# Embedding tower: ids spread by TensorE for the first two pairs, early tables in two steps, copies of products divided

### What does this kernel compute?

```python
e = stack([tbl_f[ids[:, f]] for f in range(26)], axis=1)      # (2048, 26, 128)
v = concatenate([dense[:, None, :], e], axis=1)               # 27 vectors per sample
inter = einsum('bnd,bmd->bnm', v, v)[:, rows, cols]           # upper triangle, 351 pairs
h = concatenate([dense, inter, dense], axis=1)                # (2048, 607)
h = maximum(h @ W_top1 + b_top1, 0)                           # 512
h = maximum(h @ W_top2 + b_top2, 0)                           # 256
y = h @ W_top3
```

### Which lines change?

For the first two pairs, the ids are no longer broadcast by DMA: the two pairs' ids of ten features are loaded once as 10 partitions x 512 and converted; for each selection, TensorE multiplies them with a column of the identity, repeated 128 times, which puts one feature's ids on all partitions; ScalarE stores them as integers (`ids` steps). The first three tables, taken one at a time before, are now the first alone and the next two together, and the list's places for table conversions move forward. The order of SyncE's loads changes with it. For the whole run, VectorE's two copies of each half's products are divided: the second follows after the next `select` step, whose one-hot build comes in between (`copy_rest`). No arithmetic of the layers changes.

```diff
-SINGLES = [len(STEPS) + j for j in range(len(STEPS[0][0]))]
-STEPS += [([f], STEPS[0][1]) for f in STEPS[0][0]]
+FIRST_TABLE, NEXT_TABLES = len(STEPS), len(STEPS) + 1
+STEPS += [(STEPS[0][0][:1], STEPS[0][1]), (STEPS[0][0][1:], STEPS[0][1])]
 STEP_AT = [SELECTED.index(fs[0]) for fs, _ in STEPS]
 HALF_CHUNKS = STEPS[0][1] // 2
 WIDEST = max(len(fs) for fs, _ in STEPS)
 SPREAD_SLOTS = 2
 HOT_SLOTS = 3
-SELECTIONS = [(i, q) for q in SINGLES for i in (0, 1)]
-NSINGLE = len(SELECTIONS)
+SELECTIONS = [(0, FIRST_TABLE), (1, FIRST_TABLE), (0, NEXT_TABLES), (1, NEXT_TABLES)]
+NDIVIDED = len(SELECTIONS)
 SELECTIONS += [(0, 1), (1, 1), (0, 2), (0, 3), (1, 2), (1, 3)]
 STEP_ORDER = [0, 1, 3, 2]
 SELECTIONS += [(i, q) for i in range(2, PAIRS) for q in STEP_ORDER]
+SPREAD_BY_PE = len(SELECTIONS) - (PAIRS - 2) * len(STEP_ORDER)
 PLACES = SPREAD_SLOTS + 3
-PLACE_OF = [i for _ in SINGLES for i in (0, 1)] + [2, 3, 0, 4, 1, 0]
+PLACE_OF = [0, 1, 0, 1, 2, 3, 0, 4, 1, 0]
 PLACE_OF += [(u + 1) % SPREAD_SLOTS for u in range(len(PLACE_OF), len(SELECTIONS))]
-EARLY_IDS = NSINGLE + 2
 CHUNKS_BEFORE = [sum(STEPS[q][1] for _, q in SELECTIONS[:u]) for u in range(len(SELECTIONS) + 1)]
-NARROW = CHUNKS_BEFORE[NSINGLE]
+NARROW = CHUNKS_BEFORE[2]
...
 def place_before(u):
-    return max((v for v in range(u) if PLACE_OF[v] == PLACE_OF[u]), default=None)
+    return max((v for v in range(u) if PLACE_OF[v] == PLACE_OF[u] and u >= NDIVIDED), default=None)
 def use_of_place(u):
-    return sum(PLACE_OF[v] == PLACE_OF[u] and SELECTIONS[v][1] not in (SINGLES[0], SINGLES[-1]) for v in range(u + 1))
+    return PLACE_OF[SPREAD_BY_PE:u + 1].count(PLACE_OF[u])
 def splits_until(k, half=1):
     if number < NARROW:
         return number % THIRDS // WIDEST, number % WIDEST * COLS
-    return (number + 1) % HOT_SLOTS, 0
+    return (number - NARROW) % HOT_SLOTS, 0
 def builds_after(number):
...
     last = PAIRS - 1
-    out = [("lead", 0, HALF_CHUNKS), ("table_hi", 0, 0), ("table_lo", 0, 0), ("lead", HALF_CHUNKS, THIRDS),
-           ("table_hi", 0, 1), ("table_lo", 0, 1), ("table_hi", 1, 1)]
-    early = {at: [("table_hi", k, 1)] for at, k in ((12, 2), (22, 3), (32, 4), (42, 5), (50, 6), (54, 7), (58, 8), (62, 9))}
+    out = [("ids", 0), ("ids", 1), ("lead", 0, HALF_CHUNKS), ("table_hi", 0, 0), ("table_lo", 0, 0),
+           ("lead", HALF_CHUNKS, THIRDS), ("table_hi", 0, 1), ("table_lo", 0, 1), ("ids", 2), ("ids", 3)]
+    early = {at: [("table_hi", k, 1)]
+             for at, k in ((6, 1), (12, 2), (20, 3), (25, 4), (30, 5), (33, 6), (37, 7), (41, 8), (45, 9))}
     early.update({at: [("table_lo", k, 1)]
-                  for at, k in ((9, 1), (20, 2), (28, 3), (37, 4), (45, 5), (53, 6), (57, 7), (61, 8), (65, 9))})
-    for at, step in ((51, clump(0, 0)), (55, clump(0, 1)), (59, clump(0, 2)), (63, clump(0, 3))):
+                  for at, k in ((7, 1), (13, 2), (22, 3), (27, 4), (31, 5), (35, 6), (39, 7), (43, 8), (47, 9))})
+    for at, u in ((18, 4), (23, 5), (34, 6), (36, 7), (44, 8), (60, 9)):
+        early[at] = early.get(at, []) + [("ids", u)]
+    for at, step in ((34, clump(0, 0)), (38, clump(0, 1)), (42, clump(0, 2)), (46, clump(0, 3))):
         early[at] = early.get(at, []) + step
-    singles = [step for u in range(NSINGLE) for step in chunks_of(*SELECTIONS[u])]
-    out += weave(singles + chunks_of(0, 1) + chunks_of(1, 1) + chunks_of(0, 2) + chunks_of(0, 3), early) + [("w1",)]
+    divided = [step for u in range(NDIVIDED) for step in chunks_of(*SELECTIONS[u])]
+    out += weave(divided + chunks_of(0, 1) + chunks_of(1, 1) + chunks_of(0, 2) + chunks_of(0, 3), early) + [("w1",)]
     out += weave(chunks_of(1, 2) + chunks_of(1, 3), {1: clump(1, 0), 4: clump(1, 1), 7: clump(1, 2), 18: clump(1, 3)})
     for i in range(2, PAIRS):
         t = 2 * i
...
+def divide_copies(steps):
+    out, waiting = [], []
+    last_select = max(n for n, step in enumerate(steps) if step[0] == "select")
+    for n, step in enumerate(steps):
+        out.append(step)
+        if step[0] == "copy":
+            waiting.append(("copy_rest", *step[1:]))
+        if n >= last_select or step[0] == "select":
+            out += waiting
+            waiting = []
+    return out
+PLAN = divide_copies(plan())
...
+        ident_r = sb("ident_r", [P, NSEL], f32r)
+        ids_two_i = dense[0:NSEL, 1:3, :].bitcast(i32)
+        ids_two = packed_hi[0:NSEL, 0:2, :]
...
-                at = STEP_AT[SELECTIONS[u][1]] * COLS if u < NSINGLE else 0
+                at = STEP_AT[SELECTIONS[u][1]] * COLS if u < NDIVIDED else 0
...
-        def load_first_ids(engine, i):
-            engine.dma_start(spread[:, i, 0:COLS], ids_select[i:i + 1, 0, :].to_broadcast([P, COLS])) \
-                .then_inc(s_first[i], 16)
-        def load_single_ids(engine, i):
-            n = len(SINGLES)
-            engine.dma_start(spread[:, i, COLS:n * COLS].rearrange("p (n b) -> p n b", b=COLS),
-                             ids_select[i:i + 1, 1:n, :].to_broadcast([P, n - 1, COLS])).then_inc(s_spread[i], 16)
+        def spread_banks(u):
+            n = len(STEPS[SELECTIONS[u][1]][0])
+            return [(bank_g[j // 2], j, min(2, n - j)) for j in range(0, n, 2)]
         @block.sync
         def _(sp):
                     pack_part(sp, t, n).then_inc(s_pack[t % 2], 16)
             sp.dma_start(ids_all[:, 0:2, :], ids_gather[:, 0:2, :]).then_inc(s_ids, 16)
-            load_first_ids(sp, 0)
-            load_table(sp, 0)
-            load_first_ids(sp, 1)
-            load_table(sp, 1)
-            load_single_ids(sp, 0)
-            load_single_ids(sp, 1)
-            load_table(sp, 2)
+            sp.dma_start(ids_two_i, ids_select[0:2, :, :].rearrange("i n b -> n i b")).then_inc(s_two, 16)
+            for k in range(3):
+                load_table(sp, k)
             sp.dma_start(ids_all[:, 2:TILES, :], ids_gather[:, 2:TILES, :]).then_inc(s_ids_rest, 16)
-            for k in range(3, 10):
+            load_table(sp, 3)
+            load_dense(0)
+            for k in range(4, 10):
                 load_table(sp, k)
-                if k == 3:
-                    load_spread(sp, NSINGLE)
-                    load_dense(0)
-                elif k == 6:
-                    load_spread(sp, NSINGLE + 1)
             sp.dma_start(w1_dense[:, :], w1_dense_rows).then_inc(s_w1d, 16)
+            sp.wait_ge(s_two_r, 2)
             sp.dma_start(w1_tail, w1_tail_rows).then_inc(s_w1d, 16)
...
+            def spread_ids(u):
+                i, q = SELECTIONS[u]
+                if u == 0:
+                    pe.wait_ge(s_two_r, 2)
+                else:
+                    pe.wait_ge(s_ids_act, u)
+                for dst, first, n in spread_banks(u):
+                    for j in range(n):
+                        k = STEP_AT[q] + first + j
+                        last = nc.tensor.matmul(dst[:, j * COLS:(j + 1) * COLS], ident_r[0:NSEL, k:k + 1].to_broadcast([NSEL, P]),
+                                                ids_two[:, i, :], start=True, stop=True)
+                last.then_inc(s_ids_pe, 1)
             def group(t, g):
                 u = t * NGROUPS + g
                 if u == 0:
                 if piece == 0:
                     pe.wait_ge(s_t_act, (t + 1) * NGROUPS)
                     pe.wait_ge(s_ev, evicted(last_step_of(i), s))
+                if t == 0 and piece == 0:
+                    pe.wait_ge(s_ids_act, SPREAD_BY_PE)
                 if piece % 4 == 0 and t >= 1:
                     pe.wait_ge(s_g_act, 2 * t + h - 1)
                     pe.wait_ge(s_g_dve, 2 * t + h - 1)
...
+            def store_ids(u):
+                if place_before(u) is not None:
+                    act.wait_ge(s_onehot, CHUNKS_BEFORE[place_before(u) + 1])
+                act.wait_ge(s_ids_pe, u + 1)
+                for src, j, n in spread_banks(u):
+                    last = store(ids_of(u, P)[:, j:j + n, :], src[:, 0:n * COLS].rearrange("p (n b) -> p n b", n=n))
+                last.then_inc(s_ids_act, 1)
...
+            dve.wait_ge(s_ident, 1)
+            nc.vector.tensor_copy(ident_r[0:NSEL, :], ident[0:NSEL, 0:NSEL]).then_inc(s_two_r, 1)
+            dve.wait_ge(s_two, 16)
+            nc.vector.tensor_copy(ids_two, ids_two_i).then_inc(s_two_r, 1)
...
-                if c == 0 and SELECTIONS[u][1] == SINGLES[0]:
-                    dve.wait_ge(s_first[SELECTIONS[u][0]], 16)
+                if c == 0 and u < SPREAD_BY_PE:
+                    dve.wait_ge(s_ids_act, u + 1)
                 elif c == 0:
                     dve.wait_ge(s_spread[PLACE_OF[u]], 16 * use_of_place(u))
                 if done is not None:
                     ids_of(u, SEL_P),
                     rows[0:SEL_P, c:c + 1], None, ALU.is_equal).then_inc(s_onehot, 1)
+            def copy_products(t, h, j):
+                b = h * 64 + j * GRAM_ROWS
+                return nc.vector.tensor_copy(products(t)[:, :, b:b + GRAM_ROWS],
```

(30 more changed lines are left out.)

### What did one profiled run look like?

The page is one execution under the profiler, slowest core; times in us unless marked ns, Lnnn a source line. Parts: engine busy times, 40 slices in busy tenths (PEclk is TensorE's granted clock), DMA queues, the critical chain, the costliest instruction groups (busy, mean ns, idle before and its releaser), DMA issues.

```text
span 369.2 us, 13942 instructions
## 1 busy us (share of the span) xinstructions
PE 341.6 (93%) x6144; PEld 309.4 (84%) x6144; DVE 219.3 (59%) x455; ACT 192.7 (52%) x329; POOL 266.3 (72%) x276
## 2 busy tenths in 40 slices
PE   2769999989999999999999999999999999998986
PEld 1658988878779998899998999899998999786776
DVE  4888998745563576366674576455673576424242
ACT  2335846657563555463664565553664565446431
POOL 6778777777777787777877787777877787775330
PEclk9988999999999999999999999999999999999999
DMA  6999865433433323333332334333432323232110
GB/s 164 249 249 248 210 189 158 139 85 73 113 108 82 93 76 121 93 99 82 111 105 81 97 80 113 100 98 83 112 105 75 101 79 101 71 74 54 25 24 1
DMA packets 24514, 39.89 MB, mean 108 GB/s; under 512 B 6807, under 2 KB 15367, under 8 KB 24454
## 3 DMA queue, kind: packets, MB, share of 16 engines
q0 software_dynamic: 8576, 16.89, 18.1%
q1 hardware_dynamic: 11846, 13.20, 15.2%
q10 hardware_dynamic: 4032, 8.91, 7.7%
HBM read 35.87 MB, written 0.01 MB: 97 GB/s over the span
## 4 chain that ended last, share of the span: by engine, by line
PE 79%; DVE 7%; DMA 7%; ACT 3%; issue 2%; SPq 1%; ACTq 0%; DVEq 0%
PE bank_s L522 39%; PE bank_g L553 13%; PE bank_m L572 8%; PE bank_t L537 7%; PE bank_m L615 6%; DMA products<-in_tbl 6%; PE bank_m L561 3%; DVE onehot L771 3%; DVE lo L754 2%; DMA vecs<-products 1%; PE bank_s L615 1%; ACT vecs L638 1%; PE bank_s L572 1%; ACT hi L638 1%; PE bank_s L561 1%
## 5 line engine op out<-in xcount | busy, mean ns | idle before, releaser
L492 POOL DMA_INDIRECT gathered<-in_tbl,ids_all x256 | 258.5, 1010 | 79.0 <-issue 76.5
L522 PE MATMUL bank_s<-onehot,hi 125*128 125x256 f32 x656 | 177.8, 307 | 16.1 <-DVE lo L754 8.5
L771 DVE TENSOR_SCALAR onehot<-spread,row 125x768 fp32r<-125x768 int32 (+1 forms) x278 | 134.0, 522 | 58.7 <-PE bank_s L522 51.0
L522 PE MATMUL bank_s<-onehot,lo 125*128 125x256 f32 x656 | 166.6, 288 | 0.1
L522 PEld LDWEIGHTS bank_s<-onehot,hi 125*128 125x128 f32 x656 | 127.6, 195 | 23.8 <-issue 9.9
L522 PEld LDWEIGHTS bank_s<-onehot,lo 125*128 125x128 f32 x656 | 128.4, 196 | 0.7 <-issue 0.3
L638 ACT ACTIVATE vecs<-bank_t 128x512 f32<-128x512 f32 x64 | 78.0, 1218 | 47.9 <-PE bank_t L537 39.0
L782 DVE COPY products<-bank_g 26x416 f32<-26x416 f32 x64 | 37.7, 589 | 49.0 <-PE bank_g L553 44.3
L553 PEld LDWEIGHTS bank_g<-vecs 128*26 128x26 f32 x4096 | 45.2, 103 | 20.6 <-issue 18.6
L553 PE MATMUL bank_g<-vecs 128*26 128x26 f32 x4096 | 56.1, 191 | 4.8 <-issue 3.7
L638 ACT ACTIVATE vecs<-bank_s 128x256 f32<-128x256 f32 (+1 forms) x116 | 48.9, 592 | 7.2 <-PE bank_s L522 6.9
(11 more groups left out here) (60 smaller groups left out, 187.5 us busy)
## 6 DMA issues: line engine op xcount, KB each, us to landing
spread<-in_ids_select ACTq DMA_DIRECT2D x20, 384.0 KB
gathered<-in_tbl,ids_all POOLq DMA_INDIRECT x256
products<-in_tbl SPq DMA_DIRECT2D x8, 448.0 KB
dense<-in_dense_t SPq DMA_DIRECT2D x8, 128.0 KB
spread<-in_ids_select ACTq DMA_DIRECT2D x7, 128.0 KB
packed<-products SPq DMA_DIRECT2D x14, 64.0 KB
products<-in_w_pairs SPq DMA_DIRECT2D x1, 768.0 KB, 4.3
packed<-products SPq DMA_DIRECT2D x42, 4.5 KB
```

The lines of the kernel that those rows point to most:

```text
L492: pool.indirect_dma_start(out=gathered[:, t % 2, SLOT_OF_GROUP[g] + j, :], out_offset=None, in_=tables[f - 1][:, :], in_offset=bass.Indire ...
L522: last = nc.tensor.matmul(dst[:, at:at + COLS], part[0:SEL_P, c * D:(c + 1) * D], onehot[0:SEL_P, slot, column + j * COLS:column + (j + 1) ...
L771: nc.vector.tensor_scalar(onehot[0:SEL_P, slot, column:column + n * COLS].rearrange("p (k b) -> p k b", k=n), ids_of(u, SEL_P), rows[0:SEL ...
```

### How fast was the old version?

| | before |
|---|---|
| time, median of 3 (lowest to highest) | 369.67 us (369.59 to 370.44) |
| profiled execution: its own time, its span | 370.99 us, 369.2 us |
| busy: PE, DVE, ACT, POOL | 341.6, 219.3, 192.7, 266.3 us |
| granted TensorE clock, mean | 0.991 |
| DMA moved | 39.89 MB, mean 108 GB/s |
| DMA in the first five fortieths of the span (46 us) | 164, 249, 249, 248, 210 GB/s |
| VectorE's build of one table's one-hot (125x256) | 0.33 us each |
| load of the first ids for the gathers (26 KB), issue to landing | 1.7 us |

### Faster or slower?

The edit cost 1.4% of the run time.

| | before | changed |
|---|---|---|
| time, median (lowest to highest), beside each other | 370.02 us (367.7 to 370.48) | 375.07 us (372.49 to 377.01) |
| ratio to before, 95% interval | | 1.0139 (1.0109 to 1.017) |
| profiled execution: its own time, its span | 370.99, 369.2 us | 373.44, 371.6 us |
| transposes of the last group start | 343.25 us | 345.44 us |
| last gather is issued | 338.02 us | 342.76 us |

The kernel became 1.4% slower. The two profiled executions stand 2.4 us apart, the medians 5.05 us: the traces show the kind of the loss and about half of its size.

What follows compares the result with a forecast made beforehand. TensorE's early waits for tables bound the front, with GpSimd's gathers a second path nearly as long, capping the gain: 369.7 - 2.6 (TensorE's lead) - 0.3 (gathers slowed less) = 366.8 us, range 365.0 to 368.8.

Steps and rivals of the forecast that it cites:

- the margin that the gathers left: Last group: last gather issued at 338.02, about 1.7 us to land, transposes start at 343.25; margin put at 2.6 us.
- TensorE gets ahead at the start: First 60 us: id broadcasts leave the DMA engines, tables land earlier, and the front ends 5 to 10 us sooner.
- The way that was named to a slower kernel: Front: id products, ScalarE's stores and VectorE's builds hold TensorE up in turn, 1.5 us later, 371.2 us; slower 0.06.
- The gathers cap the gain: End: once 2.6 us ahead, TensorE waits for the last gather; the tail of some 26 us behind it is unchanged.
- The gathers keep their pace, or gain 0.3 us: GpSimd's 256 gathers, 258.5 us busy: only 0.3 us gained, from gathers slowed less while tables load.
- The divided copies give nothing: VectorE's copies, whole run: no gain, as TensorE waited only 0.4 us for one-hot builds from 60 to 330 us.

### Why was the prediction wrong?

The main cause: the changed kernel ends by GpSimd's 256 gathers, and dividing VectorE's copies of the products made these longer. Its last gather is issued at 342.76 us instead of 338.02 us, lands 2.55 us after that, and the last transposes start 0.13 us later. With the copies put together again and all else kept, the kernel took 370.64 us instead of 375.07 us; with the divided copies alone, the kernel before rose from 370.00 to 373.01 us (ratio 1.009, 1.0056 to 1.0123).

The forecast took 2.6 us off for TensorE's lead, up to the margin that the gathers left, 0.3 us for faster gathers, and nothing for the divided copies. What it had wrong is the pace of the gathers. Point by point ("the front" is the first 60 us, with the id products and the early tables):

- **TensorE gets ahead at the start: right in kind, about half in size.** 5 to 10 us was forecast for the front; TensorE reached the second tile's first group 2.5 us earlier (54.70 against 57.20 us). With the copies together it was 3.9 us; no product has been copied by then, so the 1.4 us between the two are a difference of executions. The waits for tables went from 14.2 to 1.5 us, but the id products took 6.0 us, where under 3 us was forecast, and their chain brought 6.8 us of new waits, in which TensorE waits for VectorE's conversion and ScalarE's stores. The way that was named to a slower kernel, a front that ends later by these waits, is not what happened.
- **The gathers cap the gain: right.** The margin of the last group was put at 2.6 us, by a landing time of about 2.6 us from the issue; 2.55 us was measured. In the changed kernel the last transposes wait 2.23 us for the last gather; before, they waited for none.
- **The gathers keep their pace, or gain 0.3 us: this step failed.** It took the mean time of a gather for a constant of GpSimd. It isn't: a gather takes 0.944 us alone, 1.010 us on average in the kernel before and 1.028 us in the changed one. 256 of them are 4.6 us more, which used up the 2.6 us of margin and put the end 2.4 us behind that of before in the traces. Hence the sum came out as 366.8 us instead of 375.07 us. Without the division it would have failed too: with the copies together the gathers were busy for 2.3 us longer than before, and the last transposes, with TensorE 3.0 us ahead at the last tile, started at 343.18 instead of 343.25 us.
- **The divided copies give nothing: failed, and it was the dearer half.** The prediction read only TensorE's wait for one-hot builds (0.4 us). TensorE's own pace was no worse: with the division alone the last group of the fourth tile came at 94.57 us instead of 96.91 us, of which 0.7 us stood before the first copy. But from 100 to 330 us it made a gather 20 to 24 ns longer, whichever front it came with, 3.5 to 4.2 us in all (1.010 us a gather without it and 1.032 us with it in the two kernels with 28 gathers left out as well). The front's part was 21 to 37 ns a gather in the first 100 us, 1.5 to 2.7 us.

How the order of VectorE's instructions reaches GpSimd was measured by itself, in one execution with at most 16 gathers for each kind of work. Gathers beside copies out of PSUM took 0.944 us; beside bursts of two copies and three builds 0.954 us; beside the same five instructions as copy, build, copy, build, build 1.133 us; beside subtractions of two SBUF tensors 2.055 us. A gather that starts early in a build ends 0.82 us behind that build's end (in four traces of the tower, of 231 gathers that began 0.10 to 0.65 us after the start of a build, 215 ended 0.78 to 0.87 us behind its end; one that begins late in a build does so within its usual 0.94 us). Two copies in a row leave 1.18 us in which nothing from SBUF to SBUF runs on VectorE, which is longer than those 0.82 us; a single copy leaves 0.59 us, which is not. That this is why the division hurts fits the traces, but only the lengthening itself was shown.

The Trainium skill, "SBUF — State Buffer", section "SBUF: two separate sides", says that GpSimd shares a pair of SBUF ports with VectorE, that a VectorE instruction in a two-port mode, or one with two SBUF inputs against a GpSimd instruction that reads SBUF, takes it as an exclusive lock, and that descriptors of GpSimd's DMAs can't be written during a two-port one. The traces agree on the kinds of instruction: copies out of PSUM cost a gather nothing (0.944 us), builds and subtractions did (1.133 and 2.055 us). The skill's section "Who interferes with whom" on the same page says that whichever issues first has the ports for its whole instruction and the other fully blocks. The traces agree in part. The builds of 0.69 us beside gathers of 0.954 us, against 0.62 us beside gathers of 1.133 us, show that either can wait; but a build waited some 0.2 us and not for the whole gather, and 11 of the 12 gathers beside subtractions began 0.02 to 0.36 us ahead of one and waited for its end all the same.

What stays open: the traces explain 2.4 of the 5.05 us between the medians, since the executions that were traced took 370.99 and 373.44 us. Of the 4.4 us between the changed kernel with its copies divided and together they show 2.3 us, at the start of the last transposes (345.44 and 343.18 us). Why the new front lengthens gathers was not looked into. And without 28 of the 256 gathers the kernel before took 365.39 us, 4.6 us less, and the changed one 367.47 us, 7.6 us less: gathers had a price in the kernel before too, though none of its transposes waited for one. In the traces that price appears only late: with and without these gathers the first transposes of the thirteenth tile start at 272.70 and 272.55 us, the last ones at 343.25 and 339.63 us. So only the other 3.0 us can be the bound of the changed kernel alone, and whether the rest of its loss lies in the work of TensorE or VectorE is not settled: TensorE's lead of 2.9 us at the second tile was lost again by the eleventh even without the bound, with 1.5 us of it in longer waits for one-hot builds.

### What carries over to other kernels?

An engine that issues back to back for nearly the whole span is a second bound, and its pace is to be asked for like any other time: look at the spread of its single instructions (0.944 us alone, up to 2.4 us here) and at what runs beside the long ones. Where GpSimd's gathers are that path, the order of VectorE's instructions is part of their price, even where VectorE itself has time to spare (59% busy); keep its PSUM copies together, and take a saving on TensorE for real only up to the margin of the gathers.

### What did the runs show of the hardware that was not expected?

- The same two copies and three builds, in another order, changed a gather from 0.954 to 1.133 us and a build from 0.687 to 0.620 us. Who waits hangs on the moment at which they meet: a gather that began 0.10 us into a build waited for it (1.32 us), while builds that began 0.50 to 0.53 us into a gather took 0.80 us instead of 0.60 us and left the gather at 0.944 us.
- A subtraction of two SBUF tensors (1.20 us) stops a gather's issue until it ends; 12 gathers beside it took 2.055 us on average and ended 0.82 to 0.84 us behind a subtraction's end, though 11 of them had begun before it.
- A gather can meet VectorE twice: one that starts early in a build ends 0.82 us behind that build's end, and one that started 0.12 us ahead of three builds in a row ended 0.13 us behind the last of them (132.65 to 134.56 us in the kernel before with the divided copies alone).
